# Feed-forward of a decoder layer: routed rows packed without padding, tokens sorted by one-hot products

## What was changed

The routed rows are packed densely: 16 full tiles hold all 4,096. A full tile runs with the expert of its middle row boundary; a group of 128 rows in which two experts meet is run a second time in one of seven half groups, two to a step, each with its own weights. Rows computed with the wrong expert are scattered to spare rows. The order is found by one-hot products on TensorE, rows are gathered from `rows_d` by indirect DMAs, and gates are applied only when the pairs are combined. Four shared tiles run first and four last.

```diff
+FULL = 2 * S // TW
+HALVES = NE - 1
+HALF_STEPS = (HALVES + TB - 1) // TB
+COLUMNS = 2 * S // P
...
-        HEAD = 6
-        R0, R1 = HEAD, HEAD + MAX_TILES
-        NALL = S // TW + MAX_TILES
+        HEAD = 4
+        R0, H0 = HEAD, HEAD + FULL
+        F0 = H0 + HALF_STEPS
+        NC = S // TW
+        NALL = F0 + NC - HEAD
...
 # GpSimd
-            for t in range(NT):
-                for r in range(2):
+            def fetch(n):
+                if n >= R0 + 2:
+                    pool.wait_ge(f_turned, n - 1)
+                for i in range(groups(n)):
+                    at = first_column(n) + i
                     nc.gpsimd.indirect_dma_start(
-                        out=sorted_x, out_offset=bass.IndirectOffsetOnAxis(ap=slot_of[:, r, t:t + 1], axis=0),
-                        in_=rows[:, t], in_offset=None).then_inc(scattered[t // TPQ], 16)
+                        out=x_rows[:, n % 2, i], out_offset=None,
+                        in_=rows_d, in_offset=bass.IndirectOffsetOnAxis(ap=token_u[:, at:at + 1], axis=0)).then_inc(rows_in[n % 2], 16)
...
+            fetch(R0)
+            fetch(R0 + 1)
+            pool.wait_ge(dests_ready, 2)
+            for n in range(R0, F0):
+                if n + 2 < F0:
+                    fetch(n + 2)
+                send(n)
...
 # TensorE
+            def sort_tokens():
+
+                for r in (1, 0):
+                    pe.wait_ge(in_column_step, 4 if r == 1 else 7)
+                    width = COLUMNS * (r + 1)
+                    for t in range(NT):
+                        mm = nc.tensor.matmul(sorted_ps[:, 0:width], in_column[:, r, t],
+                                              weighted[:, t, 0:width] if r == 1 else weighted[:, t, 2 * COLUMNS:],
+                                              start=r == 1 and t == 0, stop=r == 0 and t == NT - 1)
+                mm.then_inc(sort_ready, 1)
...
+                if half_step(n):
+                    parts = [(column(n, i), i * P, P) for i in range(groups(n))]
+                else:
+                    parts = [(column(n, 0), 0, TW)]
...
+                    for at, first_row, w in parts:
+                        for j in range(HB):
+                            m = 0
+                            for k in range(DC):
+                                for a, c in products:
+                                    mm = nc.tensor.matmul(hps[b][:, j * TW + first_row:j * TW + first_row + w],
+                                                          weights[:, a, bass.ds(at + (k * HID + (b * HB + j) * P), P)],
+                                                          xT[:, parity, c, k, first_row:first_row + w],
+                                                          start=(m == 0), stop=(m == 5))
...
 # VectorE, step 0
+            def spread():
...
+                for r in (1, 0):
+                    first = 2 * COLUMNS if r == 0 else COLUMNS
+                    here = weighted[:, :, first:first + COLUMNS]
+                    then(nc.vector.tensor_tensor(here, bases16[:].broadcast_to([P, NT, COLUMNS]),
...
+                    then(nc.vector.tensor_tensor(target, here, token16[:].broadcast_to([P, NT, COLUMNS]), ALU.mult))
+                    for half in range(2 if r == 1 else 1):
...
+                        then(nc.vector.tensor_tensor(in_column[:, r, tiles], columns16[:].broadcast_to([P, count, P]),
...
```

More of the change, by code:

```diff
@@ L28 @@
 TW = TB * P
[L29 to L34, removed]
+FULL = 2 * S // TW
+HALVES = NE - 1
+HALF_STEPS = (HALVES + TB - 1) // TB
+COLUMNS = 2 * S // P
+NCOL = COLUMNS + NE
 NEG = -1.0e30
@@ L198, in keep @@
             return whole.enter_context(nc.sbuf_tensor(name, shape, dt))
-        rows = keep("rows", [P, NT, ROW], f32)
-        res = rows[:, :, 0:D]
+        res = keep("res", [P, NT, D], f32)
         mats = keep("mats", [P, 2 * DC * D], f32)
@@ L845, in finish @@
         NG = 4
[L846 to L849, removed]
         NI = 3 * NQ
@@ L885, in finish @@
         scan = [region(at + 5 * NT * NE + i * (PADT + NT) * NE, PADT + NT, NE) for i in range(2)]
[L886 to L890, removed]
+        rest = region(YR, NT, NE)
+        place = region(YR + NT * NE, NT, NE)
+        chosen = region(YR + 2 * NT * NE, 2, NT, NE)
+        in_column = heads[:, 0:XR].bitcast(f16).rearrange("p (r t b) -> p r t b", r=2, t=NT)
+        weighted = heads[:, XR:XR + NT * 3 * COLUMNS // 2].bitcast(f16).rearrange("p (t k) -> p t k", t=NT)
+        past = region(0, COLUMNS, NE)
+        past_mid = region(COLUMNS * NE, FULL, NE)
+        cuts = region(COLUMNS * NE + FULL * NE, NE, 2, FULL)
+        at = COLUMNS * NE + FULL * NE + 2 * NE * FULL
+        mine = region(at, NE, COLUMNS)
+        moved = region(at + NE * COLUMNS, NE, 3, COLUMNS)
         best = sb("best", [P, 2, NT, 1], f32)
@@ L898, in finish @@
         downward = sb("downward", [P, 1, NE], f32)
[L899 to L907, removed]
+        columns16 = sb("columns16", [P, 1, P], f16)
+        bases16 = sb("bases16", [P, 1, COLUMNS], f16)
+        token16 = sb("token16", [P, NT, 1], f16)
+        column32 = sb("column32", [P, 1, COLUMNS], f32)
+        row_no = sb("row_no", [P, COLUMNS, 1], f32)
+        spare_row = sb("spare_row", [P, NCOL], f32)
+        mid_row = sb("mid_row", [P, FULL, 1], f32)
+        cut_at = sb("cut_at", [P, 1, 2, FULL], f32)
+        expert_no = sb("expert_no", [P, NE], f32)
+        gates = sb("gates", [P, 2, NT], f32)
         tscan = [sb(f"tscan{i}", [P, PADE + NE], f32) for i in range(2)]
         slot32 = sb("slot32", [P, 2, NT], f32)
-        past = sb("past", [P, MAX_TILES, NE], f32)
-        expert_of = sb("expert_of", [P, MAX_TILES], f32)
+        slot_u = sb("slot_u", [P, 2, NT], u32)
+        part_u = sb("part_u", [P, 2, 2, NT], u32)
+        part16 = sb("part16", [P, 2, 2, NT], f16)
+        places = sb("places", [P, 3, NCOL], f32)
+        ends_passed = sb("ends_passed", [P, NE, 2], f32)
+        half_column = sb("half_column", [P, NE], f32)
+        half_shift = sb("half_shift", [P, NE], f32)
+        wanted = sb("wanted", [P, NCOL], f32)
+        amiss = sb("amiss", [P, NCOL], f32)
+        detour = sb("detour", [P, NCOL], f32)
+        token_u = sb("token_u", [P, NCOL], u32)
+        dest_u = sb("dest_u", [P, NCOL], u32)
+        weight_of = sb("weight_of", [P, FULL + NE], u32)
         xT = mats[:].bitcast(f16).rearrange("p (i s c n) -> p i s c n", i=2, s=2, c=DC)
@@ L960, in shared, with half_step, groups, y_count @@
         def shared(n):
-            if not isinstance(n, int) or R0 <= n < R1:
+            if not isinstance(n, int) or R0 <= n < F0:
                 return None
-            return n if n < R0 else n - MAX_TILES
-        def in_turn(engine, step, first, last, ahead=0):
-            start, pairs = R0 + 2, (R1 - ahead - R0 - 2) // 2
+            return n if n < R0 else n - F0 + HEAD
+        def half_step(n):
+            return isinstance(n, int) and H0 <= n < F0
+        def groups(n):
+            return 1 if isinstance(n, int) and n == LONE else TB
+        def y_count(n, i):
+            return n * TB + (i + 1) - (1 if isinstance(n, int) and LONE is not None and n > LONE else 0)
+        def first_column(n):
+            return (n - R0) * TB if not half_step(n) else COLUMNS + (n - H0) * TB
+        def in_turn(engine, step, first, last):
+            start, pairs = R0 + 2, (H0 - 2 - R0 - 2) // 2
             for n in range(first, start):
@@ L990, in _ @@
                              w_split_d[:, :, e * WE:(e + 1) * WE].rearrange("a p w -> p a w")).then_inc(routed_in, 16)
[L991 to L1009, removed]
+            for g in range(NQ):
+                sp.wait_ge(ln_done, NQ + g + 1)
+                sp.dma_start(rows_d[g * QB:(g + 1) * QB, :].rearrange("(t p) d -> p t d", p=P),
+                             res[:, g * TPQ:(g + 1) * TPQ]).then_inc(rows_saved, 16)
             for i in range(2):
-                sp.wait_ge(rows_out[i], 16 * TB * len(range(R0 + (i - R0) % 2, R1, 2)))
-            sp.wait_ge(released, HELD * TB)
+                sp.wait_ge(rows_out[i], 16 * sum(groups(n) for n in range(R0, F0) if n % 2 == i))
             for c in range(NC):
                 if c >= NG:
-                    sp.wait_ge(combined, c - NG + 1)
+                    sp.wait_ge(combined, TB * (c - NG + 1))
                 for r in range(2):
@@ L1020, in _ @@
                                  ).then_inc(returned_in[c % NG], 16)
[L1022 to L1034, removed]
+            def save(first_tile, tiles):
+                sp.dma_start(out[first_tile * P:(first_tile + tiles) * P, :].rearrange("(t p) d -> p t d", p=P),
+                             res[:, first_tile:first_tile + tiles]).then_inc(stored, 16)
+            for c in range(NC - 1):
+                if c % 2 == 0:
+                    sp.wait_ge(act_final, TB * (c // 2 + 1))
+                else:
+                    sp.wait_ge(pool_final, TB * (c // 2 + 1))
+                save(c * TB, TB)
@@ L1074, in _ @@
```

(206 more changed lines are left out.)

229 lines of the change are left out of this document (94 added, 135 removed).

## What the kernel has to compute

```python
def ffn(x, shared_w1, shared_w2, experts_w1, experts_w2, gate_w):     # x: 2048 tokens x 256, hidden 1024, 8 experts
    shared = silu(x @ shared_w1.T) @ shared_w2.T
    gate_logits = x @ gate_w.T
    top_k_gates, top_k_idx = top_k(gate_logits, 2)
    top_k_gates = softmax(top_k_gates, axis=1)
    gates = zeros((2048, 8)).at[arange(2048)[:, None], top_k_idx].set(top_k_gates)
    h = einsum('td,ehd->teh', x, experts_w1)
    expert_out = einsum('teh,edh->ted', silu(h), experts_w2)
    return shared + einsum('ted,te->td', expert_out, gates)

x = layernorm(x + causal_self_attention(x))        # 16 heads of 16, with biases
x = layernorm(x + linear_cross_attention(x, ctx))  # 1601 context rows
x = layernorm(x + ffn(x))
```

## The kernel as it stood

| what | value |
|---|---|
| median of 3 executions | 943.66 us (942.29 to 943.74) |
| the profiled execution | 941.99 us, span 940.2 us |
| PE (matmuls) busy | 876.7 us, 93% |
| VectorE (DVE) busy | 600.9 us, 64% |
| ScalarE (ACT) busy | 545.4 us, 58% |
| GpSimd (POOL) busy | 287.5 us, 31% |
| widening matmuls (L1252) | 1,488, 169.5 us |
| narrowing matmuls (L1269) | 1,488, 167.3 us |
| scatter of sorted rows (L1059) | 32 indirect DMAs, 32.0 us |
| scatter by token (L1067) | 46 indirect DMAs, 44.5 us |

### Profiler output for the unedited kernel

One profiled execution on the slowest core, in us unless ns is written; L12 is line 12 of the kernel. 1 busy time (PEld: TensorE's weight loads), 2 busy tenths in 40 slices (PEclk: granted clock), 3 DMA queues, 4 the chain that ended last, 5 costly groups with the idle time before them and its releaser, 6 DMA issues. The chain is left out here.

```text
span 940.2 us, 20781 instructions
## 1 busy us (share of the span) xinstructions
PE 876.7 (93%) x7690; PEld 539.8 (57%) x7691; DVE 600.9 (64%) x1220; ACT 545.4 (58%) x807; POOL 287.5 (31%) x188
## 2 busy tenths in 40 slices
PE   4799889999999999999999897998999999999992
PEld 1354333333333333333332586887899989999881
DVE  3756578888888888888882486543444444444436
ACT  3410267777777777777778575653554444555442
POOL 5000196433334444443540000670111112211126
PEclk9999699999999999999999997999999999999997
DMA  5792392444443323334222594221111111111126
GB/s 185 229 240 52 101 300 101 133 136 136 136 135 95 117 89 130 120 130 135 103 102 101 208 420 178 81 103 36 47 47 45 49 52 45 53 48 45 35 86 206
DMA packets 50710, 112.57 MB, mean 120 GB/s; under 512 B 8013, under 2 KB 35342, under 8 KB 46286
## 3 DMA queue, kind: packets, MB, share of 16 engines
q1 hardware_dynamic: 45934, 100.88, 32.6%
q0 software_dynamic: 4000, 10.43, 2.9%
q10 hardware_dynamic: 704, 0.27, 0.1%
HBM read 69.71 MB, written 41.58 MB: 118 GB/s over the span
## 5 line engine op out<-in xcount | busy, mean ns | idle before, releaser
L167 DVE TENSOR_REDUCE partial<-ring 128x1 f32<-128x512 f32 (+3 forms) x515 | 315.6, 668 | 51.4 <-PE ring L156 38.3
L668 ACT ACTIVATE probs<-scores 128x1024 f32<-128x1024 f32 (+1 forms) x320 | 269.0, 895 | 65.0 <-PE scores L717 46.8
L149 PE MATMUL ring<-kstack,qstack 48*128 48x512 f16 (+1 forms) x588 | 183.6, 354 | 4.0
L731 PE MATMUL acc<-probs,values 128*32 128x512 f32 (+3 forms) x1280 | 170.8, 544 | 0.4 <-ACT acc_sb L673 0.4
L1252 PE MATMUL turned<-mats,weights 128*128 128x256 f16 x1488 | 169.5, 274 | 0.7 <-DVE mats L1429 0.7
L1269 PE MATMUL ops<-weights,work 128*128 (+1 forms) x1488 | 167.3, 273 | 0.0
L1122 ACT ACTIVATE hid<-turned 128x512 f32<-128x512 f32 x124 | 73.8, 595 | 158.6 <-PE turned L1252 154.5
L1252 PEld LDWEIGHTS turned<-mats,weights 128*128 (+1 forms) x1488 | 146.5, 99 | 18.9 <-issue 1.1
L1269 PEld LDWEIGHTS ops<-weights,work 128*128 128x128 f16 x1488 | 145.6, 98 | 16.5
L643 POOL TENSOR_TENSOR a_w_in<-a_w_in,w_scale 128x2304 f32<-128x2304 f32 x16 | 64.4, 4027 | 295.6 <-DMA a_w_in<-w_all 295.6
L1435 DVE TENSOR_TENSOR work<-hid,work 128x512 f16<-128x512 f32 x124 | 85.7, 692 | 107.9 <-ACT work L1126 107.9
(11 more groups left out here) (175 smaller groups left out, 810.8 us busy)
## 6 DMA issues: line engine op xcount, KB each, us to landing
a_w_in<-w_all SPq DMA_DIRECT2D x16, 1152.0 KB, 7.6
w_split_d<-a_w_out SPq DMA_DIRECT2D x16, 1152.0 KB, 5.3
weights<-w_split_d SPq DMA_DIRECT2D x9, 2048.0 KB, 26.2
qstack<-q_split SPq DMA_DIRECT2D x96, 64.0 KB, 2.7
kstack<-k_split SPq DMA_DIRECT2D x96, 64.0 KB, 2.7
sorted_x<-no_token SPq DMA_DIRECT2D x1, 5980.0 KB, 27.3
attn<-sorted_x SPq DMA_DIRECT2D x23, 260.0 KB, 2.8
attn<-by_token SPq DMA_DIRECT2D x16, 256.0 KB, 3.9
```

The lines of the kernel that those rows point to most:

```text
L149: mm = nc.tensor.matmul(bank[:, at:at + w], qstack[rows, slot, t * P:(t + 1) * P], kstack[rows, slot, c:c + w], start=True, stop=not diagonal)
L167: return nc.vector.tensor_reduce(out=found[:, places[0]:places[-1] + 1:step], in_=bank[:, 0:WIDTH[n]].rearrange("p (k w) -> p k w", k=len( ...
L668: nc.scalar.activation(probs[:, s % 2, at:at + w], scores[half][:, first:first + w], ACT.Exp).then_inc(exp_done, 1)
L731: mm = nc.tensor.matmul(acc[VW * j:VW * (j + 1), QB - w:QB], values[:, h, k0 + j], probs[:, s % 2, at:at + w], start=first and qb > 0, sto ...
```

## A guess before measuring

TensorE was taken to set the feed-forward stage's pace without gaps, at 10.92 us a tile. The terms -38.2 - 3.5 - 9.5 + 8 + 36 summed to -7, thus 936 us, range 908 to 952 us.

## Timing with the edit

Run time went up by 3.5%.

The changed kernel takes 975.15 us (median of 9 executions, 972.59 to 979.97) against 943.7 us for the kernel before: a ratio of 1.0348, 95% interval 1.0325 to 1.037. It is slower by 31.5 us.

A forecast was written before the change was run, and what follows sets the result against it.

The forecast's parts named there:

- the wait for the first sorted tile: Start of the routed tiles: TensorE's 3.5 us wait for the first sorted tile was to go, -3.5 us.
- 3.5 tiles of 10.92 us gone: Feed-forward stage: 23 routed tiles become 16 full and seven half ones, so 3.5 tiles go, -38.2 us.
- two shared tiles moved behind: End of the kernel: four shared tiles instead of two cover the return of the rows, -9.5 us.
- 46.6 us of closing work: End of the kernel: 37.6 us of matmuls plus some 9 us, where 34 us more were needed before.
- a stall of some 2.1 us on 17 tiles: +36 us: Routed tiles: two scatters, then two gathers land about 7.4 us after narrowing; TensorE wants the tile after 5.24 us, +36 us.
- gathered rows landing a microsecond later than scattered ones: Routed tiles, the slower case: 17 more microseconds make 953 us; chance of slower 0.28.
- A half step should cost a full one: Half-group steps: twice the widening matmuls at half the columns, weight load no floor at 128 columns, so no extra cost.
- the masks of the one-hot products: Head, on VectorE: 6,144 elements per partition at 0.70 us per 512 stall the head by about 8 us, +8 us.
- 9 us behind them: End of the kernel: some 9 us were to follow the 37.6 us of closing matmuls.

## Review

### Why the prediction was wrong

**The outcome.** The prediction was 936 us, faster; measured were 975.15 us, slower than 943.7. The main cause is the order of GpSimd's queue. The gather of tile n+3 stood behind the two scatters of tile n, which wait until tile n is narrowed, so in each of 14 steps TensorE waited 2.6 us for rows (36.3 us in all); each wait cost another 1.7 us behind it, in matmuls at a lower clock and a later start. With the gather issued one tile earlier, ahead of the scatters, and nothing else changed, the kernel took 916.62 us, faster than before, and those 14 tiles fell from 212.8 to 152.9 us. The prediction had seen this order and priced it, at about half; that is 30 of the 40 us by which it missed.

**Stage by stage, in the profiled executions** (us; the first five tiles are four shared ones and a routed one in the changed kernel):

| stretch | before | after | change | forecast |
|---|---|---|---|---|
| up to the feed-forward stage | 575.0 | 565.7 | -9.3 | 0 |
| to the end of the fifth tile | 68.9 | 73.6 | +4.7 | +4.5 |
| the next 14 tiles | 152.9 | 212.8 | +59.9 | +29.4 |
| the other routed tiles | 109.2 | 63.0 | -46.2 | -53.7 |
| to the end | 34.2 | 57.7 | +23.5 | +12.4 |
| sum | 940.2 | 972.8 | +32.6 | -7.4 |

The forecast column sorts the prediction's terms: -3.5 for the wait for the first sorted tile, which goes, and +8 for the sort; 14 stalls of 2.1; 3.5 tiles of 10.92 us gone, two shared tiles moved behind, three stalls of 2.1; and 46.6 us of closing work in place of 34.2.

**The stall: mechanism right, size halved.** The step that failed was "a stall of some 2.1 us on 17 tiles: +36 us". The wait itself was nearly right: the chain of two scatters and two gathers was there, each 1.0 us with 0.3 us between, only the gather landed 2.7 to 2.9 us after its start where a scatter's 2.4 had been taken, so 2.6 us came out. The way in which the prediction itself would have ended slower, gathered rows landing a microsecond later than scattered ones, was not it: they landed 0.3 to 0.5 us later. What was left out is what a wait does to the matmuls after it. A tile lost 15.20 - 10.92 = 4.28 us, of which 2.6 is the wait. About 0.9 is clock: the granted clock of the stretch was 0.93, a mixture of 1.2 and 2.4 GHz, and of the 14 narrowings behind a wait five took 5.4 us and nine 6.2 to 7.1, together 12.9 us more than 14 of 5.44. With 24 matmuls that nothing reads put before each wait, all 14 took 5.4 us, the clock stayed at 1.00 and the stretch fell from 212.8 to 199.8 us, 0.93 us a tile, although more was computed. That agrees with the Trainium skill, "TensorE: Matmul & The Clock Gate", section "What's actually happening", by which the slow clock is the default and activity releases it. The remaining 0.8 us a tile is a restart: behind a wait the four transposes took 0.66 us in place of 0.44, the narrowing began 0.2 to 0.5 us later and took 5.43 us in place of 5.24 at full clock, mostly because it no longer overlapped with what ran before it. Among the full tiles this came only with the waits, and in the reordered kernel none had it; but what makes it is not shown, for that kernel has it too in the first step that widens half groups, where TensorE waited for no rows (chain: start us, us, what):

```profile
799.64 0.53 PE ops L1282 x4
800.17 0.24 issue
800.41 5.43 PE ops L1332 x48
```

In the code, TensorE loads the place of the tile's weights into a register between the turning and the narrowing; no run took that load away. Neither clock nor restart was priced, since the kernel before hardly ever stopped TensorE in this stage.

**GpSimd runs its queue in order.** The prediction read this from the code and it held: in the trace both gathers begin only after both scatters, though the turning that they wait for had ended some 20 us earlier. The Trainium skill says the same of it: "GPSIMD is per-Q7 strict FIFO" ("TensorE: Matmul & The Clock Gate", section "Architectural detail: the array is 16× 32×32, not 1× 128×128").

**The half steps: widening dearer by half.** "A half step should cost a full one" failed. 96 matmuls of 128 columns took 7.89 us in the chain where 48 of 256 take 5.24 (the pieces of 0.24 us between are left out):

```profile
852.14 7.89 PE turned L1307 x96
860.02 0.53 PE ops L1281 x4
860.80 5.43 PE ops L1331 x48
866.22 7.93 PE turned L1307 x96
```

The clock was 1.00 there, so this is 82 ns a matmul, not the 55 ns that half of 109 ns would be. The guess came from 24 matmuls of 8 columns in 0.74 us, 31 ns each, and that rate did not carry over to 128 columns. The Trainium skill gives about 81 ns for 128 columns with a weight load each ("TensorE: Matmul & The Clock Gate", section "Back-to-back issue gap"), and the trace agrees. Over seven half groups this widening took 28.7 us against the 18.3 us forecast; the stalls foreseen for the last three steps did not come: in the first of them the second gather starts at 857.09 us and needs some 2.8, and the widening lasts until 860.02.

**The end: too short by 11 us.** The prediction allowed 37.6 us of matmuls and 9 us behind them; the 9 had no row behind it. The matmuls took 37.7 us, but TensorE stopped 3.4 us for VectorE, which combines returned rows ahead of taking the tile. And GpSimd normalises six groups of 128 rows at the end where it had three; the timeline of the changed kernel shows the last matmuls and these:

```profile
953.38 2.79 PE L1331 MATMUL ops<-weights,work 128*128 128x256 f16 x24 [3.37 <-DVE res L1578]
958.38 7.72 POOL L1092 TENSOR_SCALAR res<-res,f_mean_var,f_rstd 128x256 f32<-128x256 f32 x6 [2.12 <-DVE f_shift L1605]
```

The last matmul ends at 956.2 us and the span at 972.8: 16.6 us and not 9. GpSimd's six end the chain, at 966.1 us, but VectorE's last instruction ends at 964.6, so they can explain 1.5 us of the 7.6 at most; no run changed the end, and the rest stays open.

**The head: right, in part by luck.** The sort cost the head 8.2 us (4.7 plus the 3.5 us of the old wait that went), and 8 was forecast for the masks of the one-hot products alone. They took VectorE 7.2 us, but TensorE stood still for them for only 4.7:

```profile
589.49 0.97 PE L1267 MATMUL ops<-attn 128*128 128x64 f16 x16 [2.18 <-DVE attn L1473]
593.02 0.61 PE L1267 MATMUL ops<-attn 128*128 128x32 f16 x16 [2.56 <-DVE attn L1473]
593.62 6.77 PE L1307 MATMUL turned<-mats,weights 128*128 128x256 f16 x48
```

The other 3.5 us, which were not priced, are mainly these products themselves (1.6 us) and the widening behind them, 6.77 us in place of 5.40 at a granted clock of 0.79. The index arithmetic on VectorE held TensorE up for no more than 0.3 us.

**A gain that was not seen.** The store of 6.12 MB of padding rows during attention went with the change, and the prediction did not look there. Two profiles with it enter the feed-forward stage at 575.0 us, three without it at 565.3 to 567.2 us. With the store put back the kernel took 980.18 us, 5.0 us more, and about 5 us of the earlier entry lie behind the store's issue; why the rest lies ahead of it was not settled, and the 5.0 us also hold a chance number of slow narrowings.

### What to carry to other kernels

Where one queue issues both the fetch for a later tile and the send of an earlier one, put the fetch first, as early as its buffer is free: the order alone moved this kernel from 3.5% slower to 2.6% faster. When you forecast a short stall that recurs on TensorE, price more than the wait: here 2.6 us of waiting cost 4.3 us. And price narrow matmuls from rows of their own width.

### What the runs showed of the hardware

- Idle gaps of about 2.6 us in every 15 us lowered the granted clock of the stretch to 0.93; matmuls that nothing reads, put into the gaps, brought it back to 1.00 and made the kernel 11 us faster.
- A wait had a cost behind it at full clock too: about 0.8 us a tile, in the transposes, a later start of the narrowing and overlap that was lost. What makes it was not shown.
- An indirect gather of 128 rows of 1 KB landed 2.7 to 2.9 us after its start, a scatter of the same size 2.4 us after.
- A matmul of 128 columns with its own weight load took 82 ns at full clock, one of 256 columns 109 ns.
